# Third phase of a four-phase kernel: the layernorm of a batch is made earlier, and the small uses of one PSUM bank are laid out anew

## The chip, the cores and the metric

The kernel runs on one core of a Trainium2 chip. The metric is the time of one execution on the device in microseconds (us), as the median of several runs. TensorE (PE), VectorE (DVE), ScalarE (ACT) and GpSimd (POOL) are the engines; SyncE (SP) issues the transfers. Each engine works through its own queue in order, and the queues meet only at semaphores.

## The reference

The input x is 16 batches of 512 tokens of 128 channels. Four blocks follow each other, each as x = x + block(layernorm(x)): a linear attention, an attention with a mixture of heads, a "geometric" attention, and an expert-choice block. The change is in the third:

```python
q3 = (x @ wq).reshape(b, t, h, 3)...; k3 = (x @ wk)...; v = (x @ wv)...      # h = 16 heads, 3 numbers per head
scores = einsum('bhtd,bhsd->bhts', q3, k3) * scale + (q3 . dir)[..., :, None] * (k3 . dir)[..., None, :]
attn = softmax(where(causal, scores, -inf))
out = einsum('bhts,bhsd->bhtd', attn, v).reshape(b, t, c) @ wo
```

## The kernel before

All 16 batches of x stay in SBUF as X. The third phase is `phase_geometric_attention`. Its 16 heads are handled as 8 pairs (`PAIRS`), and its work is cut into steps: `steps_of` emits step -1, step 0, then a hardware loop whose body holds two steps (steps 1 and 2, 3 and 4, up to 11 and 12: six passes, and five jumps back), then steps 13 to 16. Each engine has its own `step(n, kind)` and goes through the pairs p = 0 to 7.

In step n these things run side by side:

- The first scores of batch n + 1, which only serve the row maxima. `fill(n+1, p, i)` on PE makes part i = 0, 1, 2 of pair p in banks 0 to 3, and `largest(n+1, p, i)` on DVE reads it (a reduction of 1024, of 768, and two of 512 and 256 columns). Two buffers alternate: a fill waits for the maximum two fills back (`max_done`).
- The second scores of batch n: `second(n, p, 0..5)` on PE into banks 4 and 5, each followed by an exponential on ACT (`exps(n, p, 0..4)`, the fourth taking both banks). A `second` waits for the exponential two before it. POOL masks the diagonals (`causal`), and PE multiplies with v (`out_part`, bank 6), which ACT copies (`take_out`) in every other pair.
- Small uses of bank 7, `misc`. There is one bank, so its uses follow each other strictly: PE's `run_use` waits for `misc_taken`, the release of the use before. `plan(n)` says at which of 16 positions (two per pair, early and late) a use stands. PE's order within a pair is: fill 2, second 0 and 1, early use, fill 0 of the next pair, second 2 and 3, out_part, fill 1 of the next pair, second 4 and 5, late use.

The uses are `xnT` (transposes the normalised batch; ACT takes it), `proj` (q and k; ACT copies it, then DVE makes `rest` from the bank and that copy), `v` (ACT), `c0` and `c1` (half of the maxima transposed; ACT copies, then DVE makes `crest`), `back0` to `back3` (DVE: a reciprocal and a product), `turn` (ACT), `out` (DVE adds it to X). Uses with an ACT copy and a DVE operation are called two-step uses. DVE's `take(p - 1, ...)` takes the uses of pair p - 1 while it works at pair p.

The layernorm has three parts: `stats_of` on DVE (L53, L56, L58), `ln` on POOL (1/sqrt by a power, L1308), and `xn_of` on DVE (L64), whose output `xn` the use `xnT` transposes. `mv`, `rstd`, `xn` and `xnT` have one buffer each. Before the change, statistics of batch n + 3 come in pair 7 of step n, POOL's part in pair 7 behind `causal`, `xn_of` in pair 0 of step n + 1, the transposes at position 2 of step n + 1 and `proj` at position 3.

From `proj` a chain goes on: ACT's `second_part` and POOL's `third_part`, twelve writes to `stack` in DRAM (`write_stack` on SP), and loads into q, k1 and k2 (`load_qk`), which the fills of that batch need at pair 7. In the same way `c0` and `c1` go over POOL's `c_parts` and SP's `move_c` to the rows of q that the second scores need.

Of the kernel before, what the change touches and what calls it, by code (L numbers as in the profile page):

```python
# [13 lines left out]
B, S, C = 16, 512, 128  # L14
# [1084 lines left out]
def phase_geometric_attention(nc, X, PS, ident, Wq, Wk, Wv, Wo, head_dirs, scale):  # L1099
# [23 lines left out]
    def plan(n):  # L1123


        us = [[] for _ in range(2 * PAIRS)]

        def put(p, late, name):
            us[2 * p + late].append(name)
        if 0 <= n < B:  # L1130
            put(0, 1, "c1")
            put(4, 0, "back0")
            put(6, 0, "back1")
        if 1 <= n <= B:
            put(0, 0, "back2")
            put(2, 0, "back3")
            put(3, 1, "turn")
            put(5, 1, "out")
        if n + 1 < B:
            put(4, 1, "c0")  # L1140
        if n + 2 < B:
            put(1, 0, "xnT")
            put(1, 1, "proj")
            put(3, 0, "v")
        return us

    START = ["xnT", "proj", "v"]

    def n_uses(n):
        return sum(len(u) for u in plan(n))  # L1150
# [19 lines left out]
    with ExitStack() as ctx:  # L1170
# [19 lines left out]
        xn, xnT = sb("xn", [P, T, C]), sb("xnT", [P, S])  # L1190
# [3 lines left out]
        v_next, v = sb("v_next", [P, T, H, HD]), sb("v", [P, 2, T, H, VW])  # L1194
# [37 lines left out]

        def batch_of(name, n):

            if name in ("xnT", "proj", "v"):
                return n + 2
            if name == "c0":
                return n + 1
            if name in ("back2", "back3", "turn", "out"):
                return n - 1  # L1240
            return n
# [59 lines left out]
        @block.gpsimd  # L1301
        def _(pool):
            own = Chain(pool, pool_consts, 0)
            nc.gpsimd.memset(half[:, :], -0.5).then_inc(consts_ready, 1)

            def ln(b):
                pool.wait_ge(ln_var, b + 1)
                nc.gpsimd.tensor_tensor(rstd[:, :], var_eps[:, :], half[:, 0:1].to_broadcast([P, T]),  # L1308
                                        ALU.pow).then_inc(ln_rstd, 1)

            def place_v(b, par, v_taken):


                pool.wait_ge(misc_taken, v_taken).then_inc(pool_passed, 1)
                if not (isinstance(b, int) and b < 2):
                    pool.wait_ge(in_out, (b - 1) * GROUPS).then_inc(pool_passed, 1)
                nc.gpsimd.tensor_copy(v[:, par, :, :, 0:HD], v_next[:, :, :, :]).then_inc(v_ready, 1)

            def causal(b, p):

                e = 2 * p % HALF
                blocks = ex[:, e:e + 2, :].rearrange("p h (a n) -> p h a n", n=P)
                for done, diagonals in ((2, (0,)), (4, (T, 2 * T - 1)), (6, (2 * T,))):
                    pool.wait_ge(exp_done, b * SECONDS + 6 * p + done).then_inc(pool_passed, 1)
                    for at in diagonals:
                        ins = nc.gpsimd.affine_select(out=blocks[:, :, at, :], in_=blocks[:, :, at, :],  # L1326
                                                      compare_op=ALU.is_ge, fill=0.0, base=0,
                                                      pattern=[[0, 2], [1, P]], channel_multiplier=-1)
                ins.then_inc(masked, 1)

            def third_part(b):
                pool.wait_ge(part2_ready, b + 1)
                nc.gpsimd.tensor_tensor(parts[:, 2, :], rest[:, :], parts[:, 1, :],
                                        ALU.subtract).then_inc(part3_ready, 1)

            def c_parts(b, hf, taken):

                pool.wait_ge(misc_taken, taken).then_inc(pool_passed, 1)
                nc.gpsimd.tensor_copy(cparts[0:HALF, 1, :], crest[0:HALF, :]).then_inc(c_part2, 1)
                pool.wait_ge(c_part2, b * 2 + hf + 1)  # L1340
                nc.gpsimd.tensor_tensor(cparts[0:HALF, 2, :], crest[0:HALF, :], cparts[0:HALF, 1, :],
                                        ALU.subtract).then_inc(c_part3, 1)

            ln(0)
            own.ran(nc.gpsimd.memset(pick[:, :, :], 0.0))
            own.ran(nc.gpsimd.memset(mask_ts[:, :, :], 0.0))
            own.ran(nc.gpsimd.memset(v[:, :, :, :, :], 0.0))
            own.sync()
            own.only(nc.gpsimd.memset(v[:, :, :, :, HD:HD + 1], 1.0))
            for g in range(2):  # L1350
                rows = slice(g * GR, (g + 1) * GR)

                own.only(nc.gpsimd.affine_select(out=pick[rows, :, :], in_=pick[rows, :, :],
                                                 compare_op=ALU.not_equal, fill=1.0, base=0,
                                                 pattern=[[GR, 2], [-1, P]], channel_multiplier=1))

                own.only(nc.gpsimd.affine_select(out=mask_ts[rows, :, :], in_=mask_ts[rows, :, :],
                                                 compare_op=ALU.is_ge, fill=NEG, base=0,
                                                 pattern=[[GR, 2], [-1, P]], channel_multiplier=1))
            nc.gpsimd.memset(k1[:, :, :, :], 0.0).then_inc(keys_filled, 1)  # L1360
            nc.gpsimd.memset(k2[:, :, :, :], 1.0).then_inc(keys_filled, 1)
            third_part(0)
            place_v(0, 0, len(START))
            ln(1)

            def step(n, kind):
                for p in range(PAIRS):
                    if 0 <= kind < B:
                        causal(n, p)
                    if p == 1 and 0 <= kind < B:  # L1370
                        c_parts(n, 1, use_of(n, kind, "c1") + 1)
                    if p == 2 and 0 <= kind and kind + 1 < B:
                        place_v(n + 1, (kind + 1) % 2, misc_base(n, kind))
                    if p == 2 and kind + 2 < B:
                        third_part(n + 2)
                    if p == 5 and kind + 1 < B:
                        c_parts(n + 1, 0, use_of(n, kind, "c0") + 1)
                    if p == 7 and kind + 3 < B:
                        ln(n + 3)

            steps_of(step, pool.Fori)

        @block.scalar
        def _(act):
# [45 lines left out]
                nc.scalar.activation(parts[:, 1, :], rest[:, :], ACT.Copy).then_inc(part2_ready, 1)  # L1430

            for m, name in enumerate(START):
                run_use(name, 0, m)
                if name == "proj":
                    second_part(m + 1)

# [24 lines left out]
        def _(pe):  # L1461
# [90 lines left out]

            pe.wait_ge(w4_ready, 1)
            for m, name in enumerate(START):
                run_use(name, 0, m)
            pe.wait_ge(pool_consts, N_CONSTS)
            fill(0, 0, 0, 0)
            fill(0, 0, 1, 0)
# [39 lines left out]
        def _(dve):  # L1598
# [12 lines left out]
            def xn_of(b):  # L1611
                dve.wait_ge(ln_rstd, b + 1)
                layernorm_apply(nc, X[:, b], xn, mv, rstd).then_inc(ln_done, 1)
# [40 lines left out]
            xn_of(0)  # L1654
            stats_of(own, 1)
            run_use(own, "proj", 0, 1)
            n_start = own.n

            def step(n, kind):
                if isinstance(n, int):  # L1660
                    base = n_start + sum(n_steps(m) for m in range(-1, n))
                else:
                    base = (n - 1) * n_steps(1) + n_start + sum(n_steps(m) for m in range(-1, 1))
                own = Chain(dve, dve_steps, base)

                def take(p, late):
                    if p >= 0:
                        name, m = use_at(n, kind, p, late)
                        if name in ("c0", "c1", "proj", "out") or (name and name[:4] == "back"):
                            run_use(own, name, batch_of(name, n), m)  # L1670
                for p in range(PAIRS):
                    here = kind + 1 < B
                    if here:
                        largest(n + 1, p, 0)
                    take(p - 1, 0)
                    if p == 0 and kind + 2 < B:
                        xn_of(n + 2)
                    if p == 7 and kind + 3 < B:
                        stats_of(own, n + 3)
                    if here:  # L1680
                        largest(n + 1, p, 1)
                    take(p - 1, 1)
                    if here:
                        largest(n + 1, p, 2)
                assert own.n == n_steps(kind), (kind, own.n, n_steps(kind))

            steps_of(step, dve.Fori)
# [368 lines left out]
```

## Time and profile before

| | us |
|---|---|
| median of 3 runs (lowest, highest) | 2571.46 (2570.03, 2576.97) |
| profiled execution, its own time | 2575.65 |
| its span, first to last instruction | 2573.8 |
| PE, DVE, ACT, POOL busy over the span | 2123.7, 1884.9, 1460.9, 1387.9 |

The third phase begins near 1694 us of the span and its last addition to X starts at 2440.0. Its line numbers: L1474 and L1481 are the matmuls of `fill`, L1496 those of `second`, L1515 of `out_part`, L1527 `xnT`, L1529 `proj`, L1533 `v`, L1539 `c0` and `c1`, L1543 `back`, L1546 `turn`, L1549 `out`. On DVE L1604 is `largest`, L1624 `proj`'s rest, L1620 `crest`, L1628 and L1629 `back`, L1636 the addition to X. On ACT L1394 and L1398 are the exponentials, L1425 the copies of `c0` and `c1`. In the timelines neighbouring instructions of one kind are merged (x4 means four), and brackets give the idle time of the engine before them and what ended it; "issue" means that the profile shows nothing that the engine waited for.

### The profile page before, as it was taken

The numbers are of one execution on the slowest core, as the hardware profiler recorded it, in microseconds if no ns is written. First come the engines' busy times: TensorE is split into PE (matmuls) and PEld (weight loads), VectorE is DVE, ScalarE is ACT, GpSimd is POOL, SyncE is SP. The second block draws the span as 40 slices with busy tenths as digits, with TensorE's granted clock in tenths as the row PEclk, the third lists the DMA queues.
The fourth block names the chain that finished last, engine by engine and source line by source line (L and its number), as shares of the span: only waits on it lengthen the run. The fifth ranks groups of instructions, "written<-read, shape, count | busy, mean of one in ns | idle before, by whom it ended". The sixth has DMA issues, their size and how long they took to land. (4 is left out here: it accounts for less than half of the span.)

```text
span 2573.8 us, 45416 instructions
## 1 busy us (share of the span) xinstructions
PE 2123.7 (83%) x14145; PEld 1054.9 (41%) x14145; DVE 1884.9 (73%) x3156; ACT 1460.9 (57%) x3107; POOL 1387.9 (54%) x1268
## 2 busy tenths in 40 slices
PE   5777877689999999999999999927787888788748
PEld 2444444234444444444444444413343444444334
DVE  4878887477878778778787777648777777777273
ACT  3444443366666666666766666604666666666521
POOL 6899996366555566655555666033444444444320
PEclk8899898599999999999999999957999989999868
DMA  2000000000000000000000000011111111111062
GB/s 78 1 0 0 0 0 1 14 1 1 0 0 0 0 0 0 0 0 0 0 0 0 0 0 1 1 34 56 44 56 43 56 43 57 44 59 41 4 245 83
DMA packets 67478, 61.88 MB, mean 24 GB/s; under 512 B 8576, under 2 KB 58880, under 8 KB 67360
## 3 DMA queue, kind: packets, MB, share of 16 engines
q1 hardware_dynamic: 66208, 59.42, 7.6%
q8 instruction: 86, 1.41, 0.2%
q10 hardware_dynamic: 1152, 0.79, 0.2%
q14 instruction: 32, 0.26, 0.0%
HBM read 42.62 MB, written 17.56 MB: 23 GB/s over the span
## 5 line engine op out<-in xcount | busy, mean ns | idle before, releaser
L678 POOL TENSOR_TENSOR b_vprod<-b_xvg,b_wv 128x2560 f32<-128x2560 f32 x62 | 277.7, 4479 | 455.1 <-DVE b_wv L933 452.5
L725 ACT ACTIVATE b_probT<-banks 128x512 f32<-128x512 f32 x512 | 305.9, 598 | 323.6 <-PE banks L814 323.3
L1604 DVE TENSOR_REDUCE c_nmax<-banks 128x2 f32<-128x1024 f32 (+3 forms) x512 | 399.3, 816 | 109.2 <-PE banks L1481 108.1
L904 DVE TENSOR_REDUCE b_nmax<-banks 128x2 f32<-128x1024 f32 x256 | 312.4, 1220 | 192.2 <-PE banks L804 187.0
L1326 POOL TENSOR_SCALAR_AFFINE_SELECT c_ex<-c_ex 128x256 f32<-128x256 f32 x512 | 202.1, 407 | 377.4 <-ACT c_ex L1394 274.1
L1394 ACT ACTIVATE c_ex<-banks 128x512 f32<-128x512 f32 x512 | 277.7, 594 | 161.2 <-PE banks L1496 160.3
L714 ACT ACTIVATE b_prob<-banks,b_nmax 128x512 f32<-128x512 f32 x512 | 352.2, 688 | 20.6 <-DVE b_nmax L904 18.8
L814 PEld LDWEIGHTS banks<-ident,b_prob 128*128 128x128 f32 x2048 | 229.6, 141 | 262.4 <-issue 186.5
L814 PE MATMUL banks<-ident,b_prob 128*128 128x128 f32 x2048 | 313.9, 281 | 7.1 <-ACT b_probT L725 1.0
L825 PE MATMUL banks<-b_probT,b_v 128*64 128x512 f32 x1024 | 275.6, 616 | 30.5 <-issue 21.7
L804 PE MATMUL banks<-b_k,b_q 64*128 64x512 f32 x1024 | 294.0, 652 | 3.0 <-ACT b_prob L714 2.3
L1474 PE MATMUL banks<-c_k,c_q 64*128 64x512 bf16 (+3 forms) x1024 | 144.6, 319 | 83.3 <-DVE c_nmax L1604 44.5
L1496 PE MATMUL banks<-c_q,c_k 64*128 64x512 bf16 (+3 forms) x1024 | 158.1, 308 | 38.7 <-ACT c_ex L1398 24.3
L961 DVE TENSOR_TENSOR b_yprod<-banks,b_w 128x1280 f32<-128x1280 f32 x112 | 162.3, 1485 | 23.9 <-PE banks L848 23.7
L1515 PE MATMUL banks<-c_ex,c_v 128*32 128x512 f32 (+3 forms) x2048 | 177.2, 467 | 0.0
L361 PE MATMUL banks<-a_cum,a_last_row 128*128 128x384 f32 x288 | 122.9, 571 | 53.5 <-ACT a_cum L282 53.5
L198 POOL TENSOR_TENSOR a_outer<-a_feat,a_vone 128x1152 f32<-128x1152 f32 x64 | 151.7, 2372 | 0.0
L825 PEld LDWEIGHTS banks<-b_probT,b_v 128*64 128x64 f32 x1024 | 52.0, 135 | 224.4 <-issue 141.6
L977 DVE TENSOR_TENSOR b_y<-b_y,b_yprod 128x1280 f32<-128x1280 f32 x64 | 139.4, 2179 | 4.4
L352 PE MATMUL banks<-a_outer,a_tri 128*128 128x384 f32 x384 | 134.6, 494 | 0.0
L804 PEld LDWEIGHTS banks<-b_k,b_q 64*128 64x128 f32 x1024 | 78.5, 187 | 98.9 <-ACT b_prob L714 70.5
L466 DVE TENSOR_TENSOR a_prod<-a_cum,a_feat 128x1152 f32<-128x1152 f32 x64 | 112.6, 1760 | 7.7 <-ACT a_cum L282 6.2
(231 smaller groups left out, 3837.2 us busy)
## 6 DMA issues: line engine op xcount, KB each, us to landing
d_w<-in_L_ffn_w SPq DMA_DIRECT2D x16, 1024.0 KB, 14.5
c_stack<-c_parts SPq DMA_DIRECT2D x192, 64.0 KB, 1.9
c_k<-c_stack SPq DMA_DIRECT2D x128, 96.0 KB
c_q<-c_stack SPq DMA_DIRECT2D x64, 96.0 KB
x<-in_L_attn_x SPq DMA_DIRECT2D x16, 256.0 KB, 2.8
out<-x SPq DMA_DIRECT2D x16, 256.0 KB, 3.2
c_q<-c_shifts SPq DMA_DIRECT2D x64, 12.0 KB
c_shifts<-c_cparts SPq DMA_DIRECT2D x32, 24.0 KB
```

Of the source, the lines that this page charges most:

```text
L678: own.only(nc.gpsimd.tensor_tensor(vprod[:, :, :, :], xvg[:, i, 0:VC].rearrange("p (a e k) -> p a e k", a=1, e=E).to_broadcast([P, H, E, DH]),
L714: nc.scalar.activation(prob[:, par, hh, i, :], PS[:, 2 * (i % 2) + hh, :], ACT.Exp, bias=nmax[:, par, i, hh:hh + 1], accum_out=den[:, h + ...
L725: nc.scalar.activation(probT[:, hh, i, :], PS[:, TURN + hh, :], ACT.Copy).then_inc(turned_taken, 1)
L804: last = nc.tensor.matmul(PS[:, 2 * (i % 2) + hh, :], q[half, pr, i * P:(i + 1) * P], k[half, pr, :], start=True, stop=True)
L814: last = nc.tensor.transpose(PS[:, TURN + hh, i * P:(i + 1) * P], prob[:, pr % 2, hh, i, j * P:(j + 1) * P], ident[:, :])
L825: last = nc.tensor.matmul(PS[hh * DH:(hh + 1) * DH, ATT, :], v[:, j, 2 * pr + hh, :], probT[:, hh, j, :], start=(j == 0), stop=(j == T - 1 ...
L904: nc.vector.tensor_reduce(nmax[:, pr % 2, i, :], PS[:, 2 * (i % 2):2 * (i % 2) + 2, :], AX.X, ALU.max, negate=True).then_inc(max_ready, 1)
L961: ins = nc.vector.tensor_tensor(dst.rearrange("p i (e k) -> p i e k", e=E), att[:, :, :, hh, :].to_broadcast([P, T, E, DH]), w[:, pr % 2, ...
L1326: ins = nc.gpsimd.affine_select(out=blocks[:, :, at, :], in_=blocks[:, :, at, :], compare_op=ALU.is_ge, fill=0.0, base=0, pattern=[[0, 2], ...
L1394: nc.scalar.activation(ex[:, e + i % 2, lo:lo + BANK], PS[:, S2 + i % 2, :], ACT.Exp).then_inc(exp_done, 1)
L1515: last = nc.tensor.matmul(PS[g * VW:(g + 1) * VW, OUTB, j * P:S], v[:, par, j, h, :], ex[:, h % HALF, EXC[j]:EXC[j] + S - j * P], start=(j ...
L1604: last = nc.vector.tensor_reduce(nmax[:, hf, t, hh:hh + 2], PS[:, buf:buf + 2, c0:c0 + (t + 1) * P], AX.X, ALU.max, negate=True)
```

## The change

The layernorm of batch n + 3 now lies wholly in step n: statistics in pair 3, POOL's part in pair 4, `xn_of` in pair 6, and the transposes `xnT` at the late position of pair 6 (13 of 0 to 15). `proj` and `v` stay in step n + 1 at positions 3 and 6. `back3` goes from position 4 to 5, so that the positions behind `c1`, `proj` and `c0` (2, 4 and 10) are empty. On DVE the third `largest` of a pair goes ahead of the late use when this is `c1`, `proj` or `c0`. The prologue gets a fourth use, `xnT` of batch 1, and normalises batch 1 there.

```diff
         if 1 <= n <= B:
             put(0, 0, "back2")
-            put(2, 0, "back3")
+            put(2, 1, "back3")
             put(3, 1, "turn")
             put(5, 1, "out")
...
         if n + 2 < B:
-            put(1, 0, "xnT")
             put(1, 1, "proj")
             put(3, 0, "v")
+        if n + 3 < B:
+            put(6, 1, "xnT")
         return us
 
-    START = ["xnT", "proj", "v"]
+    START = ["xnT", "proj", "v", "xnT"]
...
         def batch_of(name, n):
 
-            if name in ("xnT", "proj", "v"):
+            if name == "xnT":
+                return n + 3
+            if name in ("proj", "v"):
                 return n + 2
...
             third_part(0)
-            place_v(0, 0, len(START))
+            place_v(0, 0, len(START) - 1)
             ln(1)
...
+                    if p == 4 and kind + 3 < B:
+                        ln(n + 3)
                     if p == 5 and kind + 1 < B:
                         c_parts(n + 1, 0, use_of(n, kind, "c0") + 1)
-                    if p == 7 and kind + 3 < B:
-                        ln(n + 3)
...
             for m, name in enumerate(START):
-                run_use(name, 0, m)
+                run_use(name, m // 3, m)
...
             run_use(own, "proj", 0, 1)
+            xn_of(1)
             n_start = own.n
...
                     take(p - 1, 0)
-                    if p == 0 and kind + 2 < B:
-                        xn_of(n + 2)
-                    if p == 7 and kind + 3 < B:
+                    if p == 6 and kind + 3 < B:
+                        xn_of(n + 3)
+                    if p == 3 and kind + 3 < B:
                         stats_of(own, n + 3)
                     if here:
                         largest(n + 1, p, 1)
-                    take(p - 1, 1)
-                    if here:
-                        largest(n + 1, p, 2)
+                    if p - 1 in (0, 1, 4):
+                        if here:
+                            largest(n + 1, p, 2)
+                        take(p - 1, 1)
+                    else:
+                        take(p - 1, 1)
+                        if here:
+                            largest(n + 1, p, 2)
```

## Rows read from the trace of the kernel before

**Rows 1.** Busy time by engine, steps 1 to 12 (PE, PEld, DVE, ACT, POOL).
```profile
1838.00:2320.00 482.00, 391.30 (x4910) 200.21 (x4907) 359.95 (x655) 310.92 (x576) 210.54 (x441) 0.95 0.18 51
```
**Rows 2.** Waits of PE, 1838 to 2320 us: total us, times, longest.
```profile
PE banks L1474 <- DVE c_nmax L1604: 31.1, 19, 2.7
PE banks L1474 <- issue: 15.9, 5, 3.4
PE banks L1496 <- ACT c_ex L1398: 14.2, 30, 0.7
PE banks L1543 <- DVE c_rest L1624: 10.0, 11, 0.9
PE banks L1527 <- DVE c_crest L1620: 9.1, 11, 0.9
```
**Rows 3.** Timeline of DVE: additions to X in steps 1, 12, 13, 14.
```profile
1837.95 0.69 DVE L1636 TENSOR_TENSOR x<-banks,x 128x512 f32 x1 [0.35 <-PE banks L1549]
...
2304.85 0.69 DVE L1636 TENSOR_TENSOR x<-banks,x 128x512 f32 x1 [0.35 <-PE banks L1549]
2347.75 0.69 DVE L1636 TENSOR_TENSOR x<-banks,x 128x512 f32<-128x512 f32 x1 [0.24 <-PE banks L1549]
2384.03 0.69 DVE L1636 TENSOR_TENSOR x<-banks,x 128x512 f32<-128x512 f32 x1 [0.23 <-PE banks L1549]
```
**Rows 4.** Timeline of ACT: copies of c1 in steps 2, 13 and 14.
```profile
1854.39 0.59 ACT L1425 ACTIVATE c_cparts<-banks 8x512 bf16<-8x512 f32 x1 [0.24 <-PE banks L1539]
...
2323.11 0.59 ACT L1425 ACTIVATE c_cparts<-banks 8x512 bf16<-8x512 f32 x1 [0.26 <-PE banks L1539]
...
2361.25 0.57 ACT L1425 ACTIVATE c_cparts<-banks 8x512 bf16<-8x512 f32 x1
```
**Rows 5.** Timeline of DVE where step 5 goes over into step 6.
```profile
2012.23 0.86 DVE L53 BATCH_NORM_STATS2 c_stats<-x 128x6 f32 x4
...
2013.78 3.00 DVE L1604 TENSOR_REDUCE c_nmax<-banks 128x2 f32<-128x768 f32 x4
...
2019.46 1.21 DVE L64 TENSOR_SCALAR c_xn<-x,c_mv,c_rstd 128x128 f32 x4 [2.68 <-POOL c_rstd L1308]
```
**Rows 6.** Timeline of POOL in steps 5 and 6.
```profile
2018.41 1.02 POOL L1308 TENSOR_TENSOR c_rstd<-c_var_eps,c_half 128x4 f32<-128x4 f32 x1
...
2045.08 0.41 POOL L1326 TENSOR_SCALAR_AFFINE_SELECT c_ex<-c_ex 128x256 f32<-128x256 f32 x1 [0.63 <-ACT c_ex L1398]
```
**Rows 7.** Timeline of PE where step 6 goes over into 7 (a jump).
```profile
2058.05 0.27 PE L1496 MATMUL banks<-c_q,c_k 64*128 64x256 bf16 x2
2061.40 0.50 PE L1474 MATMUL banks<-c_k,c_q 64*128 64x256 bf16 x4 [3.08 <-issue]
...
2068.67 0.44 PE L1496 MATMUL banks<-c_q,c_k 64*128 64x512 bf16 x2
```
**Rows 8.** Window in step 8; columns as in rows 1, then granted clock, DMA, GB/s.
```profile
2106.00:2110.00 4.00, 3.63 (x28) 1.16 (x30) 2.86 (x6) 1.08 (x2) 0.76 (x2) 0.50 0.09 20
```
**Rows 9.** Timeline of PE, step 14: second scores of pairs 2, 5, 6.
```profile
2365.83 0.39 PE L1496 MATMUL banks<-c_q,c_k 64*128 64x512 bf16 x2 [0.45 <-ACT c_ex L1398]
...
2379.29 0.38 PE L1496 MATMUL banks<-c_q,c_k 64*128 64x512 bf16 x2
...
2384.27 0.38 PE L1496 MATMUL banks<-c_q,c_k 64*128 64x512 bf16 x2
```
**Rows 10.** Costliest form on DVE, 1838 to 2320 us: busy, mean ns, idle before.
```profile
L1604 DVE TENSOR_REDUCE c_nmax<-banks 128x2 f32<-128x1024 f32 x91 | 111.0, 1220 | 28.9 <-PE banks L1481 28.9
```
**Rows 11.** Timeline of PE, step 6: second scores of pair 3, v, pair 4.
```profile
2035.74 0.47 PE L1496 MATMUL banks<-c_q,c_k 64*128 64x512 bf16 x2 [0.45 <-ACT c_ex L1398]
2036.13 1.16 PE L1533 MATMUL banks<-c_wv,c_xnT 128*128 128x128 f32 x8
...
2040.56 0.47 PE L1496 MATMUL banks<-c_q,c_k 64*128 64x512 bf16 x2
```
**Rows 12.** Timeline of PE in step -1: first fill of batch 1.
```profile
1763.38 0.61 PE L1474 MATMUL banks<-c_k,c_q 64*128 64x512 bf16 x2 [2.03 <-DMA c_k<-c_stack]
```

More of the change, by code:

```diff
@@ L1554, in _ @@
             for m, name in enumerate(START):
-                run_use(name, 0, m)
+                run_use(name, m // 3, m)
             pe.wait_ge(pool_consts, N_CONSTS)
```

## The prediction

> **What bounds the kernel now.** I read the windows first. In steps 1 to 12 no engine is full: PE works 391 of 482 us, DVE 360, ACT 311 [rows 1]. So the engines wait for each other in a ring, and the price of an edit must be read as a delay of that ring, not as busy time. The waits of PE name the places: 31.1 us for DVE's maxima (19 times, up to 2.7), 15.9 us of "issue" in exactly 5 pieces (3.1 to 3.4 each), 10.0 behind `rest` and 9.1 behind `crest`, and 14.2 for the last exponential of a pair, which is the ring itself [rows 2].
>
> The timeline shows where the first wait comes from. At the end of a step DVE's statistics run from 2012.23 to 2013.78, DVE reaches `xn_of` at 2016.8, and idles 2.68 us for POOL's power, which stands behind the last `causal` of the step [rows 5, 6]. The maxima behind it are late, and PE with them.
>
> How much that costs the ring the kernel says itself, because step 13 has no layernorm. I measure a boundary as the time from the addition to X (position 11) to the next step's copy of `c1` (position 1). Between those of the first and last rows, 1837.95 to 1854.39 and 2304.85 to 2323.11, there are twelve [rows 3, 4]: six plain ones of 16.44, 18.26, 16.26, 18.27, 16.25 and 17.46 (sum 102.9), five over a jump of the loop of 18.63, 17.72, 18.67, 17.62 and 17.20 (sum 89.8), and 18.26 from step 12 to 13. From step 13 to 14, without statistics and `xn_of`, it is 2347.75 to 2361.25, 13.50 [rows 3, 4]. The spread among the plain ones is the clock: after a stall of 2.7 us PE ran at a granted 0.50 (1.2 GHz) in step 8 and at 2.4 GHz where the boundary took 16.3; the drop costs 2.0 [rows 8]. A step is (2304.85 - 1837.95) / 11 = 42.45 long, so what lies between `c1` and the addition takes 24.9. Step 14, with neither `xnT`, `proj` nor `v`, takes 2384.03 - 2361.25 = 22.8 for it.
>
> **The change, part by part.**
>
> *POOL's part a pair earlier relative to its reader (pair 4 for pair 6; it was pair 7 for pair 0).* POOL's last select of pair 4 starts with the second scores of pair 5 and takes 0.41, the power 1.02 [rows 6], so `rstd` is there 1.5 us into pair 5. DVE will ask for it at 3.0 (below). The 2.68 us are gone with 1.5 to spare.
>
> *The cycle I add to.* In step 14 the second scores of pair 2 start at 2365.83 and those of pair 5 at 2379.29, that is 4.49 per pair, `turn`, `back0` and `c0` included. A late use that is long, `out`, makes it 2384.27 - 2379.29 = 4.98 [rows 9]. I take the second scores of a pair as time 0.
> - Pair 1: `proj` late, as long as `out`: 5.0.
> - Pair 2: `back3` late, short: 4.7.
> - Pair 3 is the expensive one. DVE ends `rest` at about 1.85 of pair 2 (it now comes behind the third maximum). Then come the first maximum of pair 3 (1.15 from start to start; 1.22 by itself, rows 10), statistics 1.55 [rows 5], the second maximum 0.96, and the two operations of `back3`, 0.5: it releases bank 7 at 6.0. PE has the scores of pair 3 at 4.7 and wants to start `v` at 5.0, but `v` waits for that release; before, position 5 lay empty between `back3` and `v`. So `v` starts at 6.1 and takes 1.1 [rows 11], fill 0 and the second scores follow at 7.5 instead of 6.4. The pair takes 5.8, against 2040.56 - 2035.74 = 4.82 before [rows 11].
> - Pair 4: 4.45. Pair 5 up to the addition: `xn_of` (1.21, rows 5) makes DVE end the second maximum of pair 6 at 5.1, and the addition starts there, not at 4.8.
> Sum from `c1`: 0.2 + 5.0 + 4.7 + 5.8 + 4.45 + 5.1 = 25.3, against 24.9. The gain from the two waits behind `crest` and `rest` (0.9 each) is thus spent in pair 3: +0.4 a step. Bounds of that term: -1.0 if DVE catches up and `v` never waits (step 13, with `proj` and `v` and both waits, has 24.6), +1.2 if DVE's lateness carries on into pair 4.
>
> DVE stays below the step as a whole: it worked 359.95 of 482 us [rows 1], 31.7 us of each 42.45 us step, and a step of 39 us still holds that, with less room than before.
>
> *Boundary.* The late `xnT` at position 13 is short on PE (0.65), but ACT takes it behind the last exponential; with back1 behind the late addition I take pair 6 at 4.8 instead of 4.5. The statistics and `xn_of` have left. 13.5 + 0.15 = 13.65; bounds 13.4 and 14.4.
>
> *The jumps.* PE's "issue" idle of 3.08 begins behind the last second scores of step 6 and ends with fill 2 of step 7, with nothing to wait for [rows 7]; there are five [rows 2] for five jumps. I keep them: nothing in them depends on DVE. Before, they ran beside DVE's wait, so taking that wait away gives nothing there. From 2061.40 the next scores but one follow at 2068.67 [rows 7], 7.3 us for what takes 5 at full clock. New boundary: 13.65 + 2.65 for the idle beyond the ring's own wait + about 1.5 for the clock = 17.8, against a mean of 17.97. The Trainium skill says the same of a jump (Runtime: NRT & Kernel Launch, Instruction fetch mechanics): a branch whose target is not in the engine's window has to fetch it before it goes on. The trace agrees, with 3.1 to 3.4 us at each of the five jumps and none elsewhere. This rule speaks against part of the gain.
>
> *Prologue.* `xn_of` and `xnT` of batch 1 move to where PE and DVE wait for the first loads; `proj` of batch 1 comes about 1.4 us earlier, and with it the loads for which PE waited 2.03 us at 1763.38 [rows 12]. Gain 1.4, bounds 0 and 2.
>
> **Sum.** Six plain boundaries 102.9 - 6 x 13.65 = 21.0; step 12 to 13 gives 18.26 - 13.65 = 4.6; step 0 to 1, taken like a plain one without the drop, 2.8; five jumps 5 x 0.17 = 0.8; thirteen steps at +0.4 are -5.2; step 13, which loses `xnT` and both waits and gets no statistics, +0.8; prologue 1.4. Together 26.2 us. The profiled execution, 2575.65 by its own time, would come to 2549.4. It stands 4.2 above the median of the runs, 2571.46, so the predicted median is 2571.46 - 26.2 = 2545.
>
> **Rivals.**
> - *More is won.* DVE catches up within pair 3, so `v` doesn't wait (term -1.0 instead of +0.4: 18 more) and the clock holds behind some jumps (up to 7 more). For it: DVE has idle time before the maxima in most pairs, 28.9 us before the first of them [rows 10]. Against it: the order written in pair 3 puts four operations before the release. It gives 2520 to 2531. A special case is that the five "issue" pieces were brought about by the stall and go away with it: 5 x 4 = 20 more, 2525. The Trainium skill's rule above speaks against that.
> - *DVE becomes the bound.* Statistics with `back3` in pair 3, `xn_of` with the addition in pair 6, and each late by another half microsecond that isn't made up: +1.2 a step and boundaries of 14.4. That takes 13 x 0.8 + 13 x 0.75 = 20 from the gain: 2565, no difference that can be told.
> - *The change doesn't do what it says.* POOL is later than computed (1.5 us of room) and `xn_of` waits in pair 6 as it did in pair 0. Then only the order around bank 7 has changed: about 2568 to 2572.
> - *Slower.* One mechanism, in pair 3: PE's new idle in front of `v` is 1.1 us, and right behind it PE waits again for exponentials. If the granted clock falls there as it does behind the 2.7 us stall, each step pays 2.0 there as well, in the middle of the densest stretch. With a wait for `v` of 2 us instead of 1.1 the step pays 0.9 + 2.0 more, 13 x 2.9 = 38 against 26 gained: 2583. It decides from 2.0 us per step on. Against it: waits of 0.9 behind `crest` and `rest` never brought a drop; the clock fell only behind stalls near 3 us.
>
> **Chances.** The forecast, 2533 to 2557: 0.60. More is won, below 2533: 0.18. DVE becomes the bound or loses part: 0.12, of which two thirds still end below 2564. No effect: 0.05. Slower: 0.05. About 0.3% (8 us) is what a measurement of this kernel can tell from no change. So faster 0.87, the same 0.08, slower 0.05. The range that holds 8 in 10 reaches from 2525, into the first rival, to 2561, into the second.
>
> **What would show it.** DVE's `xn_of` has no wait for `c_rstd`; PE's waits for `crest` and `rest` are gone; L1533 (`v`) waits about 1 us for DVE's `c_att` or its PE's idle lies there; "issue" at L1474 is still 5 pieces of 3 us; the clock stays at 1.00 over the plain boundaries; steps alternate between about 39 (plain) and 43 us (over a jump). If plain steps are 41 us or longer, the ring's price for DVE's work was mis-sized; if they are below 38.3, `v` doesn't wait.

## The result and the profile after

The changed kernel takes 2533.27 us (median of 4, 2524.88 to 2535.23) against 2572.09 beside it: a ratio of 0.984, 95% interval 0.9814 to 0.9867. The profiled execution takes 2532.07 us with a span of 2530.3. So 38.8 us are won by the medians, 43.5 between the two spans. The forecast was 2545 with a range from 2533, so the median lies at its lower edge, 0.3 us inside.

PE's waits in the changed kernel from 1838 to 2260 us, which holds steps 2 to 11 and most of step 12; the columns are total us, times, longest:

```profile
PE banks L1499 <- ACT c_ex L1397: 15.2, 43, 0.4
PE banks L1477 <- issue: 14.2, 5, 3.2
PE banks L1536 <- DVE c_att L1632: 10.9, 11, 1.0
PE banks L1546 <- DVE x L1639: 3.2, 10, 0.3
```

Against [rows 2], 31.1 us for DVE's maxima are gone, and so are the waits for `rest` and `crest`. The five pieces of "issue" stayed. A new row stands third: `v` (L1536) waits 1 us for `c_att`, the product of `back3`, in each step. The first row, the waits for exponentials, is that of the ring of PE and ACT itself.

The windows over nearly the same steps have the columns of [rows 1] and then the granted clock, 0.99 against 0.95:

```profile
1838.00:2260.00 422.00, 370.89 (x4618) 190.43 (x4622) 334.82 (x607) 295.68 (x545) 197.34 (x415) 0.99 0.19 53
```

DVE's timeline in pairs 3 and 6 of step 6 answers to [rows 5]:

```profile
2011.09 0.68 DVE L1627 TENSOR_TENSOR c_rest<-banks,c_parts 128x512 f32<-128x512 f32 x1
2011.68 1.21 DVE L1607 TENSOR_REDUCE c_nmax<-banks 128x2 f32<-128x1024 f32 x1
2012.82 0.86 DVE L53 BATCH_NORM_STATS2 c_stats<-x 128x6 f32 x4
...
2014.34 0.96 DVE L1607 TENSOR_REDUCE c_nmax<-banks 128x2 f32<-128x768 f32 x1
2015.21 0.25 DVE L1631 RECIPROCAL c_rz<-banks 128x16 f32<-128x16 f32 x1
2015.49 0.29 DVE L1632 TENSOR_TENSOR c_att<-banks,c_rz 128x128 f32<-128x128 f32 x1
...
2027.58 1.22 DVE L64 TENSOR_SCALAR c_xn<-x,c_mv,c_rstd 128x128 f32 x4
...
2029.59 0.67 DVE L1639 TENSOR_TENSOR x<-banks,x 128x512 f32 x1
```

`xn_of` has no wait: the 2.68 us for `c_rstd` are gone. On PE the same pair answers to [rows 11]:

```profile
2009.94 0.38 PE L1499 MATMUL banks<-c_q,c_k 64*128 64x512 bf16 x2
...
2014.43 0.38 PE L1499 MATMUL banks<-c_q,c_k 64*128 64x512 bf16 x2
2015.84 1.16 PE L1536 MATMUL banks<-c_wv,c_xnT 128*128 128x128 f32 x8 [1.03 <-DVE c_att L1632]
...
2020.26 0.47 PE L1499 MATMUL banks<-c_q,c_k 64*128 64x512 bf16 x2
```

The second scores of pairs 2, 3 and 4 are 4.49 and 5.83 us apart. The boundary from step 5 to 6 is 2004.83 - 1991.47 = 13.36, read from DVE's timeline and then ACT's, and a step is 2029.59 - 1991.47 = 38.12:

```profile
1991.47 0.67 DVE L1639 TENSOR_TENSOR x<-banks,x 128x512 f32 x1
```

```profile
2004.83 0.59 ACT L1428 ACTIVATE c_cparts<-banks 8x512 bf16<-8x512 f32 x1
```

Two of the jumps in PE's timeline, to set beside [rows 7], and then a window behind each:

```profile
2037.61 0.27 PE L1499 MATMUL banks<-c_q,c_k 64*128 64x256 bf16 x2
2040.89 0.34 PE L1477 MATMUL banks<-c_k,c_q 64*128 64x256 bf16 x4 [3.01 <-issue]
...
2198.26 0.34 PE L1477 MATMUL banks<-c_k,c_q 64*128 64x256 bf16 x4 [3.16 <-issue]
```

```profile
2042.00:2046.00 4.00, 4.00 (x56) 2.00 (x56) 3.23 (x7) 2.84 (x6) 1.43 (x4) 1.00 0.07 13
2201.00:2205.00 4.00, 4.00 (x48) 1.79 (x40) 2.14 (x5) 1.89 (x5) 1.17 (x3) 0.73 0.02 6
```

Behind the idle piece of 3.01 us PE stayed at 2.4 GHz; behind that of 3.16 us the clock fell (mean 0.73 in the window). Of the five boundaries over a jump, 16.86, 16.66, 15.93, 15.58 and 17.45, the third and fourth have no drop.

From the phase's first instruction on POOL to the last addition to X, 745.65 us became 704.62, 41.0 less. The other 2.5 us of the span lie outside the phase, which the change doesn't touch. The 41.0 by the terms of the forecast:

| term | forecast | measured |
|---|---|---|
| six plain boundaries | 21.0 (13.65 each) | 22.8 (13.35) |
| step 12 to 13 | 4.6 | 4.7 |
| five boundaries over a jump | 0.8 (17.8) | 7.4 (mean 16.49) |
| eleven stretches from `c1` to the addition | -4.4 (25.3) | +1.8 (24.75) |
| up to the first addition to X | 3.4 | 3.7 |
| step 13 | 0.8 | 0.65 |

### The profile page after: what moved, and what is told of

It is laid out like the page before. It is cut to its first block and busy times, and to the rows that moved or that the text cites. A ratio compares the mean times of both kernels' runs of the same rounds, so it can differ in the third digit from the quotient of the medians.

```text
span 2530.3 us, 45398 instructions
## 1 busy us (share of the span) xinstructions
PE 2124.5 (84%) x14145; PEld 1055.4 (42%) x14145; DVE 1884.2 (74%) x3156; ACT 1463.7 (58%) x3107; POOL 1390.6 (55%) x1268
## 3 DMA queue, kind: packets, MB, share of 16 engines
HBM read 42.62 MB, written 17.56 MB: 24 GB/s over the span
## 5 line engine op out<-in xcount | busy, mean ns | idle before, releaser
L1499 PE MATMUL banks<-c_q,c_k 64*128 64x512 bf16 (+3 forms) x1024 | 173.7, 304 | 44.4 <-ACT c_ex L1397 25.3
L961 DVE TENSOR_TENSOR b_yprod<-banks,b_w 128x1280 f32<-128x1280 f32 x112 | 162.3, 1485 | 23.9 <-PE banks L848 23.7
L1477 PE MATMUL banks<-c_k,c_q 64*128 64x512 bf16 (+3 forms) x1024 | 143.8, 315 | 35.1 <-issue 14.2
L1518 PE MATMUL banks<-c_ex,c_v 128*32 128x512 f32 (+3 forms) x2048 | 169.6, 450 | 0.0
```

The lines of the kernel that those rows point to most:

```text
L1499: last = nc.tensor.matmul(PS[:, S2 + e, c0:c0 + S - j * P], k2[rows, par, p, j * P:(j + 1) * P], q[rows, par, p, j * P:S], start=(at == 0) ...
L1518: last = nc.tensor.matmul(PS[g * VW:(g + 1) * VW, OUTB, j * P:S], v[:, par, j, h, :], ex[:, h % HALF, EXC[j]:EXC[j] + S - j * P], start=(j ...
```

## The experiments

All ratios are to the kernel before, with 95% intervals; the changed kernel stands at 0.984. Lengths of boundaries and stretches come from the profile of each run.

**Only the layernorm earlier**

```diff
 (kernel before, DVE)
-                    if p == 7 and kind + 3 < B:
+                    if p == 3 and kind + 3 < B:
                         stats_of(own, n + 3)
 (POOL)
-                    if p == 7 and kind + 3 < B:      # behind causal and c_parts
+                    if p == 4 and kind + 3 < B:      # behind causal
                         ln(n + 3)
```

> The kernel before with only the statistics (pair 3) and POOL's power (pair 4) moved; xn_of stays in pair 0, the uses of bank 7 and DVE's order stay. Theory A (the gain is the wait for rstd at the end of a step, given to all engines at once): the wait of 2.7 us goes, xn_of runs in DVE's idle time, and the statistics lie behind back3's release, so v does not wait. Plain boundary near 13.4 us instead of 17.2, median near 2536, nine tenths of the whole gain. Rival B (the layout of bank 7 brings a third or more of the gain): boundaries fall as well but the stretch between c1 and the addition stays at 24.9 or grows to 25.9 with the statistics in it; median 2545 or more.

2535.49 us, ratio 0.9859 (0.9842 to 0.9877): by the ratios 1.41% of the whole change's 1.60%, nine tenths. The two intervals overlap, so the remaining tenth isn't clear of noise. Its plain boundaries are 13.33 or 13.34 but for the first, 13.53, and its stretch is 24.96 (24.92 before, 24.75 with the whole change). Theory A holds. `rest` and `crest` are still waited for, and that costs almost nothing against the changed kernel, which pays with `v`. PE's waits in this run:

```profile
PE banks L1474 <- issue: 14.8, 5, 3.4
PE banks L1543 <- DVE c_rest L1624: 10.0, 11, 0.9
PE banks L1527 <- DVE c_crest L1620: 9.2, 11, 0.8
```

**Only the layout**

```diff
 (kernel before)
-            put(2, 0, "back3")
+            put(2, 1, "back3")
 (and DVE's third maximum ahead of c1, proj and c0, as in the change)
```

> The kernel before with only back3 at position 5 and the third maximum ahead of c1, proj and c0 on DVE; the layernorm and xnT stay where they were. Theory A: one wait of 0.9 us for rest goes per step, the wait for crest in front of xnT grows by up to 0.5, the wait for rstd stays: 14 steps at 0.4 to 0.9, median 2559 to 2567. Rival B: 2558 or less.

2585.24 us, ratio 1.004 (1.0027 to 1.0053): slower, outside what either theory gave. The wait for `rest` went, but with `xnT` still directly behind `c1`, DVE's new order makes `crest` later, and `xnT` waits longer than the 1.4 that I had allowed (0.9, and up to 0.5 more). PE's timeline in this run:

```profile
2029.00 0.65 PE L1527 MATMUL banks<-ident,c_xn 128*128 128x128 f32 x4 [1.57 <-DVE c_crest L1620]
```

The stretch is 25.2 instead of 24.9. In the profiled execution, with 2577.94 the shortest of the five, another 4.7 us went before the first addition to X; I did not trace them. So DVE's new order loses where `xnT` stands directly behind `c1`; the next run prices it where that position is empty.

**Without DVE's new order**

```diff
 (changed kernel)
-                    if p - 1 in (0, 1, 4): largest(n + 1, p, 2) before take(p - 1, 1)
+                    take(p - 1, 1) before largest(n + 1, p, 2), in every pair
```

> The changed kernel with DVE's old order (late use ahead of the third maximum everywhere). If DVE's idle time behind ACT's copies (0.4 to 0.9 us, three times a step) matters, each step is 0.3 to 1 us longer, median 2537 to 2546. If it lies beside the ring of PE and ACT, within 1 us of the changed kernel, 2533.

2542.67 us, ratio 0.9871 (0.9856 to 0.9885), inside the range that the first sentence gave. The stretch is 25.58 in eight of eleven steps (25.40 to 25.42 in three) instead of 24.75: DVE idles 0.91 for ACT's copy, comes later to `back3` and to the addition, and PE waits 1.47 for `v`. So the order is worth 0.8 us a step here, 0.3% in all.

**back3 directly behind proj again**

```diff
 (changed kernel)
-            put(2, 1, "back3")
+            put(2, 0, "back3")
```

> The changed kernel with back3 back at position 4, directly behind proj. My walk: v no longer waits for back3 (pair 3 about 1.1 us shorter), but back3 itself waits for rest, which DVE now makes behind the third maximum (1.3 to 1.6 us): step length within 0.5 us of the changed kernel, 2530 to 2538. Rival (the empty position behind proj is what pays): 1 us or more longer per step, 2545 or more.

2547.75 us, ratio 0.9888 (0.9865 to 0.9911), with a wide spread (2534 to 2553). The median lies in the range of the rival, but not for its reason: no plain step is 1 us longer. The walk was right about the plain step, 38.36 against 38.12: 1.03 in front of `v` is exchanged for a wait of `back3`. PE's timeline in this run:

```profile
2058.61 0.65 PE L1546 MATMUL banks<-ident,c_oT 128*128 128x128 f32 x4 [1.58 <-DVE c_rest L1627]
```

Most of the rest of the loss is in the jumps, with a mean of 17.56 instead of 16.49 and two idle pieces of 4.44 and 4.53 us; PE also waits up to 0.6 for the loads of `c_k` (2.7 us in 6 pieces). Why the jumps are longer here is open.

**Statistics behind back3's operations**

```diff
 (changed kernel, DVE)
-                    if p == 3 and kind + 3 < B:      # ahead of the second maximum
-                        stats_of(own, n + 3)
 ...
                         take(p - 1, 1)
+                        if p == 3 and kind + 3 < B:
+                            stats_of(own, n + 3)
```

> The changed kernel with one move on DVE: in pair 3 the statistics come behind the second maximum and back3's two operations instead of ahead of them. Theory (the 1.03 us that PE waits in front of v, 12 times, is the statistics' doing and lies on the ring): pair 3 falls from 5.83 us to about 4.9, each of 13 steps is 0.9 shorter, median near 2521. Rival (the ring has another bound there, as the third maximum that now comes 1.55 us later and holds fill 1 of the next pair): no change, or PE waits for c_nmax instead, 2531 to 2536.

2520.37 us, ratio 0.9799 (0.9781 to 0.9816), as the theory said: 12.9 us less than the changed kernel by the medians, 10.5 by the ratios. The stretch is 23.9 to 24.0, 0.8 shorter, and DVE's timeline in pair 3 of this run reads:

```profile
2007.95 0.96 DVE L1607 TENSOR_REDUCE c_nmax<-banks 128x2 f32<-128x768 f32 x1 [0.59 <-PE banks L1484]
2008.83 0.25 DVE L1631 RECIPROCAL c_rz<-banks 128x16 f32<-128x16 f32 x1
2009.11 0.29 DVE L1632 TENSOR_TENSOR c_att<-banks,c_rz 128x128 f32<-128x128 f32 x1
2009.32 0.86 DVE L53 BATCH_NORM_STATS2 c_stats<-x 128x6 f32 x4
```

Among PE's waits the row for `v` shrinks:

```profile
PE banks L1536 <- DVE c_att L1632: 2.1, 11, 0.2
```

The same four statistics, three instructions further back in DVE's queue, hold nothing up any more but for 0.2 us in front of `v`.

**The changed kernel written out**

```diff
-            emit(-1, -1)
-            emit(0, 0)
-            with j_loop(0, (B - 4) // 2) as j:
-                emit(j * 2 + 1, 1)
-                emit(j * 2 + 2, 2)
-            for n in range(B - 3, B + 1):
+            for n in range(-1, B + 1):
                 emit(n, n)
```

> The changed kernel with the loop of the third phase written out in full: no jump back. If PE's five idle pieces of 3 us are the fetch behind a jump, they go, and with them the drops of the clock: five boundaries fall from 16.5 to 13.4, 15.7 us in all, median near 2518. Rival (the pieces are not the jump's but come with the position in the code, or straight code has fetches of its own): less than 5 us.

2517.10 us, ratio 0.9779 (0.9763 to 0.9796). No "issue" row is left among PE's waits, every boundary is 13.42 or 13.43, and the window over its steps has a clock of 1.00:

```profile
1838.00:2260.00 422.00, 380.83 (x4780) 193.75 (x4784) 346.50 (x628) 304.08 (x562) 205.76 (x430) 1.00 0.20 56
```

The boundaries over the five jumps had summed to 82.5 us, so the jumps cost 82.5 - 5 x 13.4 = 15.4 us.

**The kernel before written out**

The same edit, on the kernel before.

> The kernel before, written out in full in the same way. Theory (before the change the five pieces ran beside DVE's wait for rstd): the boundaries over a jump fall only from 18.0 to that of a plain one, 17.2, so 4 us in all, median near 2568. Rival (they were paid in full): 15 us, 2557.

2553.68 us, ratio 0.996 (0.9931 to 0.999). Seven of the twelve executions took 2551 to 2554 us and five 2576 to 2580, so neither the median nor the ratio describes a typical one. The profiled one, 2551.96, has every boundary between steps 1 and 13 at 16.31 or 16.32 and a clock of 1.00. It is 20.6 us below the median of the kernel before beside it, 2572.57, which is nearer to the rival's 15 than to the theory's 4. The boundaries fell from a mean of 17.59 to 16.32, because no drop of the clock was left, at the jumps or elsewhere; the stretches fell as well, from 24.92 to 24.64. That part of the theory was wrong: I had taken the mean plain boundary, drops included, as the floor. Why writing out takes away the drops behind DVE's wait, which is still 2.7 us long, is open.

**And once more, for its profile**

> The kernel before, written out, once more, for a profile: seven of its twelve executions lay at 2551 to 2554, five at 2576 to 2580. The difference of 26 us is 13 boundaries at 2.0 us, the price of a drop of the granted clock behind the wait for rstd. If this execution is one of the long ones, its boundaries are 18.3 instead of 16.3 and the windows behind them show a clock of 0.5; if it is one of the short ones, 1.00 throughout, and the question stays open.

2553.74 us, again one of the short ones: 16.31 at every boundary, clock 1.00. So what happens in the long executions stays open. That 26 us is 13 drops at 2.0 us fits, but isn't shown.

**POOL's power a pair later**

```diff
 (changed kernel, POOL)
-                    if p == 4 and kind + 3 < B:      # behind causal
+                    if p == 5 and kind + 3 < B:      # behind causal and c_parts
                         ln(n + 3)
```

> The changed kernel with POOL's power a pair later (pair 5, behind causal and c_parts), which brings DVE's wait for rstd back, now in pair 6. Theory: DVE waits 2 to 4.5 us there (the power cannot start before the last exponential of pair 5), each of 13 steps pays about the length of the wait less 1 us, median 2555 to 2575, and xn_of names c_rstd as its releaser 12 times or more. Rival (the end of the step was the expensive place, not the wait): less than 10 us.

2624.59 us, ratio 1.0183 (1.0162 to 1.0203): 91 us over the changed kernel, where the theory allowed 22 to 42 and the rival less than 10. DVE waits 4.75 us for `c_rstd` in pair 6, and PE more than that in front of `back1`. From this run, DVE's timeline, PE's timeline, and the window behind the next such wait:

```profile
2025.76 1.20 DVE L64 TENSOR_SCALAR c_xn<-x,c_mv,c_rstd 128x128 f32 x4 [4.75 <-POOL c_rstd L1311]
```

```profile
2028.55 1.11 PE L1546 MATMUL banks<-ident,c_oT 128*128 128x128 f32 x4 [5.12 <-DVE x L1639]
```

```profile
2074.00:2078.00 4.00, 3.86 (x22) 1.56 (x26) 2.61 (x6) 1.09 (x2) 0.34 (x1) 0.50 0.01 3
```

The stretch grows by the whole wait, 24.75 to 29.55, and the plain boundary behind it by 2.2 to 2.8 with the clock at 0.50 in its first part. So the wait for `rstd` is paid in full in the middle of a step too, and a second time through the clock; the end of the step was no special place.

**Both improvements together**

Statistics behind `back3`, and written out.

> The changed kernel with both: statistics behind back3's operations, and the third phase written out. If the wait in front of v and the jumps are separate prices, they add: 12 to 13 us and 16 us, median 2504 to 2508, every plain step near 37.5. If the two share a cause, 2512 or more.

2506.91 us, ratio 0.9731 (0.9717 to 0.9746), the best kernel here. Steps take 37.57. The two prices add: the ratios of the single moves, 0.0041 and 0.0061 under the changed kernel's 0.984, give 0.9738.

**xn_of behind the addition, too**

```diff
 (the run before, DVE)
-                    if p == 6 and kind + 3 < B:      # ahead of the second maximum
-                        xn_of(n + 3)
 ...
                         take(p - 1, 1)
+                        if p == 6 and kind + 3 < B:
+                            xn_of(n + 3)
```

> The kernel of the run before with xn_of in pair 6 behind the addition to X instead of behind the first maximum. PE now waits 0.3 us for the addition in every step; that wait would go: 11 to 13 times 0.3, 3 to 4 us less. Rival: the third maximum comes 1.15 us later and with it the first maximum and back1's release in pair 7, so that xnT or fill 1 waits: no gain or up to 0.5 us more per step.

2531.40 us, ratio 0.9835 (0.982 to 0.985): 24 us lost. The direction is the rival's, the size is more than its 0.5 us a step. The boundary is 15.04 instead of 13.43, because `xnT` must now wait in every step, as PE's timeline in this run shows:

```profile
2031.81 0.66 PE L1525 MATMUL banks<-ident,c_xn 128*128 128x128 f32 x4 [1.09 <-DVE c_att L1627]
```

The wait is for `back1`'s release of bank 7, not for `xn`. DVE's timeline shows that `xn` was ready 2.6 us earlier, at 2029.20, and that the third maximum of pair 6 and the first of pair 7 stood between it and `back1`; POOL's timeline follows:

```profile
2026.50 0.69 DVE L1634 TENSOR_TENSOR x<-banks,x 128x512 f32<-128x512 f32 x1 [0.23 <-PE banks L1547]
2027.10 2.10 DVE L64 TENSOR_SCALAR c_xn<-x,c_mv,c_rstd 128x128 f32<-128x128 f32 x4
2029.12 2.14 DVE L1602 TENSOR_REDUCE c_nmax<-banks 128x2 f32<-128x512 f32 x3
2031.19 0.24 DVE L1626 RECIPROCAL c_rz<-banks 128x16 f32<-128x16 f32 x1
2031.46 0.29 DVE L1627 TENSOR_TENSOR c_att<-banks,c_rz 128x128 f32<-128x128 f32 x1
```

```profile
2027.30 1.16 POOL L1339 TENSOR_TENSOR c_cparts<-c_crest,c_cparts 8x512 bf16<-8x512 f32 x1
```

There is a second reason. `xn_of` takes 2.10 us here in all eleven steps, where it took 1.22 in the run before: the second of its four instructions takes 1.18 instead of 0.43 and ends 0.09 us behind POOL's product for `c_parts`, which runs at the same time. Together `back1` releases the bank 5.25 us after the start of the addition, against 3.54 in the run before. The statistics had more room behind them: `back0`, the next use that DVE releases, stands five maxima further on, `back1` only two.

## Why the prediction was right, point by point

- **How near it was.** The gain was forecast as 26.2 us and came to 38.8 by the medians. The mechanism held, but two terms of the sum were mis-sized, by 6.2 and 6.6 us, and that the median still lies in the range, by 0.3 us, is luck: one of the four executions, 2524.88, lies outside.
- **What bounds the kernel, and the price of a boundary.** Right. Step 13, the only one without a layernorm, gave 13.50 for a boundary; the changed kernel has 13.35 to 13.36 at every plain one, and the run with only the layernorm moved has 13.34 at all but the first. Moving statistics and power brings nine tenths of the gain, as that run shows; the boundaries over the jumps, which fell too, are in it.
- **POOL's 1.5 us of room.** Right: no wait for `c_rstd` behind the prologue; in step 6 the power ends at 2026.16, 1.42 us before `xn_of` starts. One pair later there is none, and it costs 91 us.
- **The walk through pairs 1 to 6.** Pair 3 was met (5.8 against 5.83, wait in front of `v` 1.1 against 1.03), pair 1 as well (4.95), pair 4 too (4.44). The term "+0.4 a step" was mis-sized: pair 2 takes 4.49, not 4.7, and the addition comes 4.88 behind the second scores of pair 5, not 5.1. The stretch is 24.75 instead of 25.3, so the term is -0.17, worth 6 us over the eleven steps. I had made `back3` in pair 2 and `xn_of` ahead of the addition too dear: 4.49 is what a pair takes in step 14 as well.
- **The sign for `v`.** It failed. I had written that plain steps below 38.3 us mean that `v` doesn't wait. They take 38.12, and `v` waits 1.03 in each. With that wait down to 0.2 they take 37.3, as the run with the statistics behind `back3` shows.
- **The jumps.** That the idle pieces belong to the jumps was right: the five stayed (14.2 us against 15.9), and in the written-out run none is left and 15.4 us are gone. The Trainium skill (Runtime: NRT & Kernel Launch, Instruction fetch mechanics) holds that a jump out of the engine's window has to fetch its target. The written-out run agrees in so far as the pieces go with the jumps; that they are a fetch, no row here shows. But the boundary over a jump came to 16.49, not 17.8, that is 6.6 us in all. I had charged each with 1.5 us for the clock, and it fell behind three of the five only. That was the second half of my rival "more is won", named but left out of the sum. How many of the five fall is not settled by the end of DVE's stall: it was four in the run without DVE's new order, and all five, with a mean of 16.82, in the run with the statistics behind `back3`.
- **Plain boundaries** were 0.3 us shorter than taken, 1.8 us in all. Prologue and step 13 were met.
- **Rivals.** DVE did not become the bound. The changed kernel's 2533 is the border between forecast and "more is won". "No effect" and "slower" are out; but the run with the late power shows that the mechanism of the slower rival, a wait in the middle of a step that also costs the clock, is real once the wait is 4.75 us instead of 1.03.
- **A slip in the chances.** By their parts they give 0.86 for faster and 0.09 for the same, not 0.87 and 0.08.

## What to carry to other kernels

When several engines pass work round a ring with none of them full, price a stall by a stretch of the same kernel that lacks it, not by the engine's idle time. For an operation with slack, look at what stands behind it in its engine's queue: which release of a shared buffer comes next, and how far on. The statistics, 1.5 us long, moved behind three instructions were worth 10 to 13 us here, because the next release lay more than a pair away; the same move of `xn_of` lost 24, because it held up a release two maxima on, and because it came to run beside a product of POOL. And a wait at a boundary hides part of what the loop costs there: a jump added 0.8 us to the mean boundary before (17.97 against 17.15) and 3.1 after (16.49 against 13.35). That doesn't mean that the loop was cheap before: written out, the kernel before was about 20 us shorter in seven of twelve executions.

## What the runs showed of the hardware that was not expected

- A stall of about 2.6 to 3.4 us on PE was followed by a drop of the granted clock in some places and not in others of the same execution, and not by its length: in the changed kernel the clock fell behind idle pieces of 2.63, 2.71 and 3.16 us and stayed at 1.00 behind 2.66 and 3.01. The shortest of them in PE's timeline, and the window behind it:

```profile
1960.99 0.51 PE L1477 MATMUL banks<-c_k,c_q 64*128 64x256 bf16 x4 [2.63 <-issue]
```

```profile
1961.00:1964.00 3.00, 3.00 (x26) 1.81 (x28) 1.02 (x2) 1.08 (x2) 0.41 (x1) 0.50 0.41 108
```

- In the kernel before, stalls of 2.69 us behind the same instruction stand at boundaries of 16.3 and of 18.3. Written out, with every step 40.95 or 40.96 us long, it had no drop at any boundary from step 1 to 13 in two profiles, and its executions fell into two groups 26 us apart.
- One of DVE's four `xn_of` instructions took 1.18 us instead of 0.43 while POOL worked on a product of two tensors, and ended 0.09 us behind it, in each of eleven steps. What the two share, no run here shows.
- The written-out changed kernel has steps of 38.32 us where the looped one has plain steps of 38.12: 0.15 of this lies in the stretch (24.90 against 24.75) and 0.07 in the boundary. Its cause is open; the stretch of the kernel before became shorter by the same edit.
